# Second layer of a binary-weight FFN with tokens stationary and 512 features moving, its output transposed by DMA

### What does this kernel compute?

```python
xn = layernorm(x)                        # per core: 2048 tokens, 1024 features
q, k, v = split(xn @ in_proj_w.T)        # 16 heads of 64; q and k are rotated (RoPE)
p = softmax(q k^T / 8, where 0 <= tq - tk < 250)
s = (p v) @ out_proj_w.T
h = relu(s0 * ([xn, -xn] @ pm(k0))) * 2  # 2048 -> 4096, pm(k) is +1 or -1
h = relu(s1 * (h @ pm(k1))) * 2          # 4096 -> 4096, the second layer
h = s2 * (h @ pm(k2))                    # 4096 -> 1024
out = x + s * silu(h)
```

### Which lines change?

Blocks 1 to 3 compute the second layer in another form; block 0 keeps the old one. A unit (`unit`) is now one product of 128 tokens (`c` is 0 or 1) with 512 features (`G` from 0 to 3): the tokens stand still as weights (f16), and in each of 16 matmuls 512 features of two neighbouring ring slots move (fp8). There are 56 units in a block, as there were 56 products, and the two halves `c` of a product follow each other. The result comes out with tokens on partitions. ScalarE writes the ReLU as f16 into the buffers of the partial sums and issues a DMA transpose of 128 x 512 into `h2`, 32 of them in a block. The DMA transposes of the probabilities and of `xn` are issued by ScalarE too, in all blocks. Buffers of partial sums are written again only after the transpose out of them has landed, and the third layer and its sums (`h2_sums`) wait for the transposes. The scores of blocks 1 to 3 use banks 4 to 7, the attention a free bank of the four of the second layer. Two weight tiles are loaded at every second unit. In blocks 1 and 2 the third layer has its product 5 ahead of 2.

```diff
...
 F1_ORDER = [1, 6, 2, 7, 5, 4, 3]
-F2_ORDERS = [[1, 2, 5, 6, 7, 4, 3]] * (NB - 1) + [[1, 5, 6, 7, 4, 3, 2]]
+FT_ORDER = [1, 2, 6, 7, 4, 5, 3]
+FT_OUT = {2: "c11", 4: "c21", 5: "c22", 3: "c12"}
+QUAD_OF = {"c11": "a11", "c21": "a21", "c22": "a22", "c12": "a12"}
+F2_ORDERS = [[1, 2, 5, 6, 7, 4, 3]] + [[1, 5, 2, 6, 7, 4, 3]] * (NB - 2) + [[1, 5, 6, 7, 4, 3, 2]]
...
     h2 = sbuf("h2", [128, 4 * 4096], F16)
-    ringF = [sbuf(f"ringF{i}", [128, 4096], U8) for i in range(8)]
+    ringA = sbuf("ringA", [128, 8 * 4096], U8)
+    ringF = [ringA[:, i * 4096:(i + 1) * 4096] for i in range(8)]
...
+    s1h = [at(f"s1h_{i}", [128, 512], F16, s1[i], 0) for i in range(2)]
+    s2h = [at(f"s2h_{i}", [128, 512], F16, s2[i], 0) for i in range(2)]
+    s3h = [at(f"s3h_{i}", [128, 512], F16, s3[i], 0) for i in range(2)]
...
+    def ft_done(b, G, m, c):
+        return 70 * b + 14 * G + 2 * FT_ORDER.index(m) + c + 1
+
+    def ft_unit(t):
+        G, u = divmod(t, 14)
+        return G, FT_ORDER[u // 2], u % 2
+
+    def ft_bank(G, m, c):
+
+        return 2 * ((G + (m in (6, 7, 4))) % 2) + c
+
+    def av_bank(b, c):
+
+        if b == 0:
+            return 7
+        G, u = divmod(6 * c + 9, 14)
+        return ft_bank(G, 1 if 4 <= u < 10 else 6, 1)
+
+    def hT_done(b, G, q, c):
+        return s_hT[q][c], 16 * (4 * (b - 1) + G + 1)
+
+    def score_bank(b, j, hh):
+        return (4 if b else 3) + 2 * j + hh
+
     def f2_done(b, c, m):
         return 7 * wg2(b, 0) + 2 * F2_ORDERS[b].index(m) + c + 1
...
             ring_seq.append(("d", b, g))
-        for g in range(8):
-            for m in F1_ORDER:
-                ring_seq.append(("f1", b, g, m))
+        for G in range(4):
+            for m in FT_ORDER:
+                for i in range(2):
...
                     if b:
-                        if t:
+                        if t >= 2 and t % 2 == 0:
+                            load_seq(base + 14 + t)
                             load_seq(base + 15 + t)
...
-                    if t % 3 == 0 and 1 <= t // 3 <= 16:
-                        prob_transpose(b, t // 3 - 1)
-                    for j in range(4):
-                        if b + 1 < NB and t == LN_SLOT[j] + 4:
-                            xn_transpose(4 * (b + 1) + j)
...
+                bank_free[bk] = (a_av, 8 * b + c + 1)
+
+            def unit(b, t):
+
+                G, m, c = ft_unit(t)
+                w_no = wg(b, 2 * G + c)
+                bk = ft_bank(G, m, c)
+                fresh = m in (1, 6, 5)
+                if c == 0:
+                    for i in range(2):
+                        key = ("f1", b, 2 * G + i, m)
+                        if m in RAW:
+                            e.wait_ge(v_conv, conv_no[key])
+                        else:
+                            ring_wait(e, key)
+                if fresh:
+                    wait_bank(bk)
+                if G == 0 and c == 0:
+                    if m == 1:
+                        e.wait_ge(a_f0, 32 * b + 30)
+                    elif m == 2:
+                        e.wait_ge(a_f0, 32 * b + 32)
+                    elif m == 6:
+                        e.wait_ge(v_h1, 8 * b + 8)
+                if m == 2:
+                    e.wait_ge(a_s1, w_no + 1)
+                elif m == 7:
+                    e.wait_ge(d_s2, w_no + 1)
+                elif m == 4:
+                    e.wait_ge(d_s3, w_no + 1)
+                elif m == 3:
+                    e.wait_ge(d_c22, w_no + 1)
+                slot = ring[("f1", b, 2 * G, m)][0]
+                w = ringA[:, slot * 4096:slot * 4096 + 8192].bitcast(F8).rearrange("p (j k n) -> p j k n", j=4, k=16)
+                a = quad(h1, LEFT[m])
+                for kc in range(16):
+                    ins = e.matmul(ps[bk][:], a[:, kc * 256 + c * 128:kc * 256 + c * 128 + 128], w[:, :, kc, :],
+                                   start=fresh and kc == 0, stop=kc == 15, skip_group_check=True)
+                ins.then_inc(p_w, 1)
+                if m == 2:
+                    bank_free[bk] = (a_c11, w_no + 1)
+                elif m == 4:
+                    bank_free[bk] = (d_c21, w_no + 1)
+                elif m == 3:
+                    bank_free[bk] = (d_c12, w_no + 1)
...
+                    e.wait_ge(*hT_done(b, 3, {1: "c11", 2: "c12", 4: "c22"}[m], c))
...
-                    product(b, g, F1_ORDER[pos])
+                    if b == 0:
+                        product(g, F1_ORDER[pos])
+                    else:
...
+            def ft_evict(b, t):
+                G, m, c = ft_unit(t)
+                w_no = wg(b, 2 * G + c)
+                if m == 1:
+                    e.wait_ge(p_w, ft_done(b, G, 1, c))
+                    e.wait_ge(a_r21, w_no - 1)
+                    if G:
+                        e.wait_ge(*hT_done(b, G - 1, "c21", c))
+                    e.copy(s1[c][:], ps[ft_bank(G, 1, c)][:]).then_inc(a_s1, 1)
+                elif m == 2:
+                    e.wait_ge(p_w, ft_done(b, G, 2, c))
+                    if G:
+                        e.wait_ge(*hT_done(b, G - 1, "c22", c))
+                    e.activation(s3h[c][:], ps[ft_bank(G, 2, c)][:], AF.Relu, scale=sg[:, 1:2]).then_inc(a_c11, 1)
+                elif m == 4:
+                    e.wait_ge(d_c21, w_no + 1)
+                    e.activation(s1h[c][:], s1[c][:], AF.Relu, scale=sg[:, 1:2]).then_inc(a_r21, 1)
+                elif m == 5:
+                    e.wait_ge(d_c22, w_no + 1)
+                    e.activation(s3h[c][:], s3[c][:], AF.Relu, scale=sg[:, 1:2]).then_inc(a_r22, 1)
+                elif m == 3:
+                    e.wait_ge(d_c12, w_no + 1)
+                    e.activation(s2h[c][:], s2[c][:], AF.Relu, scale=sg[:, 1:2]).then_inc(a_r12, 1)
+
+            def prob_transpose(b, s):
+                c, h = divmod(s, 2)
+                e.wait_ge(v_p, 32 * b + 2 * s + 2)
+                if 8 * b + c >= 2:
+                    e.wait_ge(p_av, 8 * b + c - 1)
+                dst = PT[c % 2][:, h * 1536:(h + 1) * 1536].rearrange("p (n t) -> p n t", n=12)
+                e.dma_start_transpose(dst, Pb[s % 2][:]).then_inc(s_pt[c % 2][h], 16)
+
+            def h2_transpose(b, t):
+                G, m, c = ft_unit(t)
+                if m not in FT_OUT:
+                    return
+                q = FT_OUT[m]
+                w_no = wg(b, 2 * G + c)
+                e.wait_ge({"c11": a_c11, "c21": a_r21, "c22": a_r22, "c12": a_r12}[q], w_no + 1)
+                src = {"c11": s3h, "c21": s1h, "c22": s3h, "c12": s2h}[q][c]
+                dst = quad(h2, QUAD_OF[q]).rearrange("p (k n) -> p k n", k=16)
+                e.dma_start_transpose(dst[:, 4 * G:4 * G + 4, c * 128:c * 128 + 128], src[:]).then_inc(s_hT[q][c], 16)
+
...
                 for t in range(57):
-                    if t:
+                    if t and b:
+                        ft_evict(b, t - 1)
+                    elif t:
                         f1_evict(b, (t - 1) // 7, F1_ORDER[(t - 1) % 7])
                     g, pos = divmod(t, 7)
                     s, r = divmod(t, 3)
+                    if t and b:
+                        h2_transpose(b, t - 1)
+                    if r == 0 and 1 <= s <= 16:
+                        prob_transpose(b, s - 1)
+                    for j in range(4):
+                        if b + 1 < NB and t == LN_SLOT[j] + 4:
+                            xn_transpose(4 * (b + 1) + j)
                     if s < 16 and r < 2:
                         exps(b, s, r)
...
+                if m in (6, 7, 4, 5, 3):
+                    if m == 6 and G:
+                        e.wait_ge(*hT_done(b, G - 1, "c12", c))
+                    elif m == 7:
+                        e.wait_ge(*hT_done(b, G, "c11", c))
+                    bank = ft_bank(G, m, c)
+                    combine(b, wg(b, 2 * G + c), m, bank - {6: 1, 7: 1, 4: 1, 5: 2, 3: 2}[m], ft_done(b, G, m, c))
 
             def combine(b, w_no, m, bk, done):
...
                             wsum(g + 1, pos)
-                    elif t < 55:
-                        conv(("f1", b, (t + 1) // 7, F1_ORDER[(t + 1) % 7]))
+                    elif t < 54:
+                        G, m, _c = ft_unit(t + 2 - t % 2)
+                        conv(("f1", b, 2 * G + t % 2, m))
...
```

More of the change, by code:

```diff
@@ L149, in build_nc @@
     s_xT = sem("dma_xT")
+    s_hT = {q: [sem(f"dma_h2T_{q}_{c}") for c in range(2)] for q in ("c11", "c21", "c22", "c12")}
     p_f0 = sem("pe_f0")
@@ L265, in build_nc @@
     for b in range(1, NB):
-        for g in range(8):
-            for m in F1_ORDER:
+        for G in range(4):
+            for m in FT_ORDER:
                 if m in RAW:
-                    conv_no[("f1", b, g, m)] = len(conv_no) + 1
+                    for i in range(2):
+                        conv_no[("f1", b, 2 * G + i, m)] = len(conv_no) + 1
         for m in F2_ORDERS[b]:
@@ L367, in ring_key_free @@
         if kind == "f1":
-            return [(p_w, f1_done(*key[1:]))]
+            _k, b, g, m = key
```

(80 more changed lines are left out.)

31 lines of the change are left out of this document (9 added, 22 removed).

### What did one profiled run look like?

The page is one execution under the profiler, slowest core; times in us unless marked ns, Lnnn a source line. Parts: engine busy times, 40 slices in busy tenths (PEclk is TensorE's granted clock), DMA queues, the critical chain, the costliest instruction groups (busy, mean ns, idle before and its releaser), DMA issues.

```text
span 1526.8 us, 31016 instructions; the slowest of 8 cores (1520.7 to 1526.8 us)
## 1 busy us (share of the span) xinstructions
PE 1488.9 (98%) x11120; PEld 1014.6 (66%) x11120; DVE 831.3 (54%) x1923; ACT 540.8 (35%) x1004; POOL 89.1 (6%) x164
## 2 busy tenths in 40 slices
PE   5899999999999999999999999999999999999998
PEld 2346888884444788887444488888644458888853
DVE  4687777675465645554237555444434654445424
ACT  4345656544253333331122243333103233334211
POOL 2101011012110000000010000000010000000000
PEclk9999999999999999999999999999999999999999
DMA  9965887897883678876473276687554247666732
GB/s 290 314 239 166 231 210 192 215 204 259 271 274 125 191 187 193 198 173 195 158 210 101 93 229 176 187 201 184 164 202 155 95 141 181 169 176 176 197 125 83
DMA packets 182773, 287.47 MB, mean 188 GB/s; under 512 B 121312, under 2 KB 121440, under 8 KB 180064
## 3 DMA queue, kind: packets, MB, share of 16 engines
q1 hardware_dynamic: 163712, 207.88, 49.3%
q0 software_dynamic: 18912, 77.61, 15.8%
HBM read 217.29 MB, written 41.94 MB: 170 GB/s over the span
## 4 chain that ended last, share of the span: by engine, by line
PE 92%; DMA 4%; DVE 2%; issue 1%; ACT 1%; SPq 1%; DVEq 0%; ACTq 0%
PE ps L858 50%; PE ps L743 12%; PE ps L915 12%; PE ps L765 7%; PE ps L936 4%; PE ps L778 3%; DMA ringF<-k0b 3%; PE ps L794 2%; PE ps L814 2%; DMA ringF<-k 1%; DMA ringP<-wps 0%; SPq L380 0%; ACT ringP L997 0%; DVE ringF L1178 0%; ACT g L1065 0%
## 5 line engine op out<-in xcount | busy, mean ns | idle before, releaser
L858 PE MATMUL ps<-h,ringF 128*128 128x256 f16 x6368 | 707.1, 273 | 0.3 <-DVE s L1336 0.3
L858 PEld LDWEIGHTS ps<-h,ringF 128*128 128x128 fp8e4 x6368 | 617.2, 98 | 84.4 <-issue 10.5
L743 PE MATMUL ps<-xn,ringF 128*128 128x512 f16 x1024 | 238.6, 383 | 5.1 <-DVE ringF L1180 5.1
L1018 ACT ACTIVATE P<-T,mng 128x384 f16<-128x384 f32 (+2 forms) x256 | 149.4, 584 | 140.7 <-DVE mng L1351 140.7
L743 PEld LDWEIGHTS ps<-xn,ringF 128*128 128x128 fp8e4 x1024 | 100.9, 99 | 129.1 <-issue 11.1
L915 PE MATMUL ps<-ringF,h 128*128 128x512 fp8e4 x768 | 171.0, 379 | 0.0
L1004 ACT ACTIVATE h<-ps,small 128x512 f16<-128x512 f32 x128 | 87.8, 688 | 220.9 <-PE ps L743 220.9
L1351 DVE CUSTOM_DVE_ANT_0 T<-ps,mask 128x384 f32<-128x384 f32 (+2 forms) x256 | 124.3, 528 | 39.5 <-PE ps L794 39.3
L915 PEld LDWEIGHTS ps<-ringF,h 128*128 128x128 f16 x768 | 75.2, 98 | 89.9
L765 PE MATMUL ps<-xn,ringP 128*128 128x512 f16 x512 | 122.9, 383 | 5.9 <-DVE qT L1277 3.2
L1329 DVE TENSOR_TENSOR s<-s,ps 128x512 f32<-128x512 f32 x40 | 27.5, 687 | 137.5 <-PE ps L858 83.3
(11 more groups left out here) (111 smaller groups left out, 1169.8 us busy)
## 6 DMA issues: line engine op xcount, KB each, us to landing
ringF<-k SPq DMA_DIRECT2D x130, 512.0 KB, 4.3
ringF<-w1s SPq DMA_DIRECT2D x96, 512.0 KB, 3.7
stage<-wp POOLq DMA_DIRECT2D x20, 1024.0 KB, 15.5
ringP<-wps SPq DMA_DIRECT2D x40, 512.0 KB, 5.0
ringF<-w0s SPq DMA_DIRECT2D x24, 512.0 KB, 5.5
ringF<-w2s SPq DMA_DIRECT2D x24, 512.0 KB, 3.7
wps<-ringP POOLq DMA_DIRECT2D x16, 512.0 KB, 10.2
w1s<-ringF POOLq DMA_DIRECT2D x16, 512.0 KB, 4.9
```

The costliest lines, as they stand in the source:

```text
L743: ins = e.matmul(ps[bk][:], w[:, col:col + 128], xn[:, kc * 512:kc * 512 + 512], start=kc == 0, stop=kc == 7)
L858: ins = e.matmul(ps[bk][:, fc * 256:fc * 256 + 256], w[:, col:col + 128], a[:, kc * 256:kc * 256 + 256], start=fresh and fc == 0 and kc == ...
L1018: e.activation(dst, src, AF.Exp, bias=mng[:, col:col + 1], scale=-1.0, accum_out=sums[:, col:col + 1]).then_inc(a_exp, 1)
```

### How fast was the old version?

| quantity | value |
|---|---|
| median of 3 runs | 1529.59 us (1529.06 to 1535.23) |
| profiled execution | 1528.34 us, span 1526.8 us |
| TensorE matmul busy | 1488.9 us (98% of the span) |
| VectorE busy | 831.3 us (54%) |
| ScalarE busy | 540.8 us (35%) |
| chain that ended last | TensorE 92%, DMA 4%, VectorE 2% |
| its largest line | L858, matmuls of the second layer, 50% |
| HBM traffic over the span | 170 GB/s |

### Faster or slower?

The edit cost 2.2% of the run time.

The changed kernel takes 1563.79 us (median of 4 runs, 1557.81 to 1571.27) against 1529.89 us: ratio 1.022, 95% interval 1.0196 to 1.0244. It is 34 us slower; the forecast was 1521 us. Executions in which the four cores of one die ran at a lower granted clock throughout, and so some per cent longer, are left out of all times and ratios.

A forecast was written before the change was run, and what follows sets the result against it. It took TensorE alone to bound the second layer of blocks 1 to 3. From 1529.6 us it took 13 off for wider matmuls and added 5 of stalls: 1521.6, rounded to 1521 us, range 1513 to 1535.

The forecast's parts named there:

- the strongest way to a slower kernel: New transposes' issues of 1.6 us and more stall TensorE 1.5 to 2 us per burst; 1537 us; any slowdown 0.22.
- 4 us of stalls in blocks 1 to 3: Twelve stretches of six units each ending in a transpose: ScalarE some 2 us behind, slack 2 to 3 us.
- the median of 1.6 us: Time a transpose of probabilities holds its issuing queue, used for ScalarE's load; new transposes were estimated at 1.3 us each.
- the gain of the wider matmuls: Second layer, blocks 1 to 3: 168 products replaced by 512-column units, each 0.078 us shorter, 13 us off the path.
- the start of the third layer: It has room: c11 has long landed and the sums are needed two units later; no loss counted.
- The starts of the blocks: Two weight tiles are converted before the first unit; about 1 us of new stalls.

The follow-up runs named there:

- the old form: The kernel before, changed only so that ScalarE issues its transposes of the probabilities and of `xn`; 1554.44 us, ratio 1.0136.

### Why the prediction of a small gain was wrong

It forecast 1521 us, a gain of 13 us less 5 us of new stalls (the sum gives 1521.6); the kernel takes 1563.79 us, 2.2% more than before.

**Main cause.** ScalarE can do nothing else while it issues a DMA transpose. With all transposes issued by the queue of SyncE instead, and everything else of the change kept, the kernel takes 1531.3 us (0.9974 of the kernel before on the same chip, against 1.022), and the second layers of blocks 1 to 3 fall from a mean of 214.1 us to 208.2, 208.0 on most cores. With SyncE issuing and ScalarE merely held by small copies they rise again, to 210.4 us with 1.3 us in place of each issue for the output and 2.2 us for one of the probabilities, and to 220 us with 3.8 us where that one stands behind another. At the three places of a block where TensorE stalls, the changed kernel's ScalarE takes 5.02 us from a ReLU to the next exponential, 1.19 us of it for one issue and 2.65 us for the next, and TensorE is idle for 1.57 us; with the short holds it is 4.08 and 0.63 us, with the long ones 5.80 and 2.28 us. In all three TensorE waits for what goes beyond about 3.45 us. The Trainium skill, page "DMA: Bandwidth & Descriptors", section "Issuing engines are not separate DMA queues", says that the time a sequencer needs to initiate a DMA is "usually small relative to the DMA itself". In these traces it is not small: 1.19 of 4.2 us for a new transpose and 1.65 of 5.2 us for one of the probabilities (medians of core 5), and at most 7.7 us of issue on that core. The Trainium skill, page "Perfetto Trace Analysis", section "What 'DMA-bound' means", calls such slices on the issuing engine's track the generation of descriptors and not the movement of data; by the runs here what matters is which engine has them.

**Right: the mechanism of a loss, named as the strongest way to a slower kernel.** The prediction saw ScalarE fall behind in the units that end in a transpose, with exponentials and VectorE coming late by it. That is the stall of the chain: 1.19 and 3.88 us of issue, then exponentials, scaling, conversion, TensorE. One link differs: it had VectorE late with a combination, and it was late with the conversion of a weight tile, in all of these stalls. The time it named for that way, 1537 us, was 27 us too low.

**Wrong: 4 us of stalls in blocks 1 to 3.** They cost 6.1 us a block (214.1 less 208.0 us), 18 us in all. The step that failed is the length of an issue: the median of 1.6 us was put in for each transpose of the probabilities. At the three places of a block where it counts, in a run of units that each end in a transpose and directly behind the issue of one, it took 2.65 us in the mean and up to 4.10. From there on TensorE's idle time grows by a microsecond for each microsecond of issue. With 1.6 us there, each stall would have been 0.5 us (an estimate: 1.57 less 1.05 us), nine of them about 5 us, near the 4 us of the forecast; they were 1.57 us each, 14 us in all. The rest of the 18 us is made up of smaller waits and of 1.2 us a block that ran at the lower clock. The row with the issues showed a maximum of 4.4 us before the change; the sum did not use it, since a long issue cost SyncE nothing. Why the issue is longer at some places is not shown: directly behind a transpose of the output it took 1.5 to 1.7 us at some places of the block and 2.6 to 3.4 us at others, and with SyncE issuing the lengths at the three places are much the same (2.4 to 3.1 us).

**Left out: block 0.** Its matmuls are the same, so the sum had no term for it. But its transposes of the probabilities and of `xn` moved to ScalarE too, which also converts weights there (1.9 us each). Its second layer went from 210.0 to 219.6 us. In the kernel before, with nothing changed but who issues, that stage took 226.3 us and the kernel 1.0136 of its time. With SyncE issuing and ScalarE held for 3.8 us for each transpose of the probabilities it took 221.9 us. In the changed kernel this stage has issues up to 7.7 us. TensorE is idle there for 9.0 us in the mean of the cores, against 2.0 before: 5.2 us of it behind a copy that ScalarE makes late, after the issues of a transpose of the probabilities and of one of `xn`, and 1.9 us behind late landings, on two of the eight cores. The granted clock falls after the long stops: of core 5's second layer in block 0, 17 us ran at 0.5, the 1.2 GHz level, against none before; at half speed that is up to 8.5 us of its 22 us. So the hold is the larger part here, and late landing the smaller. In the kernel before with its issues moved it is the other way round, 4.4 us behind the copy and 8.9 us behind landings, one of which came 33.7 us after the start of its issue; why a landing takes so long is open.

**Half right: the gain of the wider matmuls.** 13 us were forecast, from 110.3 ns for 256 columns and 215.8 ns for 512. It is 210.3 less 208.0 us a block, 6.9 us in all. The 110.3 ns came from a stretch between scores; over 192 matmuls without them it was 21.07 us, 109.7 ns. And the new units run at 217.0 ns (96 in 20.83 us), not at the third layer's 215.8. Contiguous moving columns, in a kernel that so paired weights and features wrongly, did not change that (208.0 us again).

**Right: the start of the third layer.** It waits for the last transposes, and the third layer takes 62.4 us, as before. The starts of the blocks, where 1 us in all was forecast for two conversions, cost 0.2 us each on undisturbed cores (98.25 us for the stage against 98.02).

The terms for the mean core: 6.9 us gained, 18 lost in blocks 1 to 3, 9.6 in block 0, about 2 in the first layers, which is the 22.7 us by which the mean span grew (1523.1 to 1545.8). The slowest core, which is the metric, is a different one from run to run and 29 us longer in the profiled execution. Even with the stalls gone, the change is worth only 0.26%: of the 6.9 us the metric keeps about 4.

The start of block 1 is longer on some cores, up to 106.8 us in the changed kernel and 107.0 with SyncE issuing, against 98 to 99 before. The chain of core 3 of the changed kernel shows the wait there:

```profile
396.23 16.69 DMA out<-ob
...
413.57 7.37 DMA ob<-x
```

A store of the output lands late, so does the load of `x` that waits for its buffer, and VectorE, ScalarE and TensorE wait in turn, TensorE for 6.6 us. The kernel before has such a store of up to 16.6 us too, without the wait of TensorE. Why they take so long is open.

Why the new transposes were not put on ScalarE and those of the probabilities left on SyncE: the Trainium skill, page "DMA: Bandwidth & Descriptors", section "Silent corruption: two transposing streams in flight at once", says that transposes issued from SP and from ACT can corrupt each other when in flight together. No run here shows that; such a split was not run.

### What carries over to other kernels?

Count the issue of a DMA as work of the engine that issues it, with its length at the places where others wait, or the longest in the trace, and not with the median, and give it to an engine on which nobody waits within that time. When a change moves an old operation to another engine, sum it in every stage where it occurs, also in those whose own work stays the same. An engine that is 35% busy can still have no slack at the place that matters: here ScalarE had 3.45 us there and took 5.02.

### What did the runs show of the hardware?

An issue of a transpose of 128 x 512 f16 took 1.19 us at the median, 87% of them under 1.25 us, up to 2.9 us. One of 128 x 1536 f16, always the same instruction, took 1.3 us at least. At most it took 5.3 us in the kernel before and 8.0 us in the run with short holds, both issued by SyncE, and 7.7 us in the changed kernel and 11.4 us in the old form, both issued by ScalarE. While ScalarE issued, it started none of its other work: TensorE waited for what went beyond 3.45 us, whether an issue or a copy took the time. In one stretch of the old form, 36 us long, with the transposes in a second queue beside loads and stores, the DMA engines moved 115 to 123 GB/s and one transfer took 33.7 us from the start of its issue to its landing. With all transposes in SyncE's queue the longest took 14.3 to 21.2 us in three kernels. A matmul of 512 moving fp8 columns took the same 217.0 ns (96 in 20.83 us) with its columns in one run or in four.
